# First attention of a two-layer kernel, computed on raw transposed columns

### What is the reference?

```python
xn = _layernorm(x, axis=-1)                       # (x - mean) * rstd, no affine part
# first attention, applied to h = xn; H = 8 heads of HD = 16
fl = (h @ Wl.T).reshape(b, n, H, HD).transpose(0, 2, 1, 3)
fr = (h @ Wr.T).reshape(b, n, H, HD).transpose(0, 2, 1, 3)
sl = jnp.einsum('bhnd,d->bhn', _leaky(fl), att_l[0])      # _leaky: x if x > 0 else 0.01 x
sr = jnp.einsum('bhnd,d->bhn', _leaky(fr), att_r[0])
score = (sl[:, :, :, None] + sr[:, :, None, :]) / TEMPER
p = jax.nn.softmax(score, axis=-1)
ctx = jnp.einsum('bhnm,bhmd->bhnd', p, fr)
h_sa = ctx.transpose(0, 2, 1, 3).reshape(b, n, d)
y = h + h_sa @ Wf.T
# then a layernorm of y with gamma and beta; the result, the input x
# and the feed-forward part of xn are added up
```

### Which lines change?

The program receives a second, transposed copy `h_t` of the input, and the attention vectors as a 128 x 16 matrix. The mean is taken out of the weights (`wc`, each weight minus the mean over the input features) instead of out of the tokens. The raw transposed columns, 512 tokens at a time, are multiplied by `wc`; ScalarE writes 0.01 times the product, VectorE the maximum of both; eight products with 8 columns each give the scores, which are multiplied by rstd afterwards. Token statistics and the quantisation of the feed-forward weights are placed between these steps on VectorE. For the context, raw rows of `x` are the stationary side of a product with 8 columns of exponentials times rstd. The result (features x heads of a sequence) is then projected by the right weights, masked to its own head, multiplied by Wf, and laid out block-diagonally in `g_bd`. One product of 512 columns with the turned row factors gives the attention result of four tiles; VectorE adds the raw tile times rstd. The mean of the token is left out of that sum, since the layernorm behind it takes it away. The rounds are written out without hardware loops, in two blocks instead of four.

```diff
+        xT = sba("xT", [P, TOK])
+        w_lr = sba("w_lr", [P, 2 * D])
+        wc = sba("wc", [P, 2 * D])
+        att_sb = sba("att_sb", [P, 2 * H0])
+        wf = sba("wf", [P, D])
+        part_of = sba("part_of", [P, P])
+        mask = sba("mask", [P, H0])
+        lk = [sba(f"lk{j}", [P, 2 * BANK]) for j in range(2)]
+        s_all = sba("s_all", [P, NT * 2 * H0])
...
+                def load_xT(c):
+                    w = TOK // TCH
+                    sp.dma_start(xT[:, c * w:(c + 1) * w], h_t[:, c * w:(c + 1) * w]).then_inc(chunk_in[c], 16)
+
+                def load_x(c):
+                    step = NT // XCH
+                    sp.dma_start(x[:, c * step * D:(c + 1) * step * D].rearrange("p (t d) -> p t d", d=D),
+                                 h[c * step * P:(c + 1) * step * P, :].rearrange("(t p) d -> p t d", p=P))\
+                      .then_inc(chunk_in[TCH + c], 16)
+
+                sp.dma_start(w_lr[:, :], w_lr_t).then_inc(lr_loaded, 16)
+                sp.dma_start(att_sb[:, :], att).then_inc(lr_loaded, 16)
+                load_xT(0)
+                load_x(0)
+                load_xT(1)
...
+                dve.wait_ge(wm_ready, 1)
+                dve.tensor_tensor(wc[:, :], w_lr[:, :], bank[6][:, 0:2 * D], ALU.subtract).then_inc(wc_ready, 1)
+                quant = fp4_steps(dve, w_nat[:, :], w_amax[:, :], w_scale[:, :], w_inv[:, :], wq_t1[:, :],
+                                  wq_t2[:, :], w_nat[:, :], WC // BLK)
+                for p in range(PR):
+                    dve.wait_ge(low_ready, p + 1)
+                    dve.tensor_tensor(lk[p % 2][:, :], lk[p % 2][:, :], banks[:, p % 2 * 2 * BANK:(p % 2 + 1) * 2 * BANK],
+                                      ALU.max).then_inc(leaky_ready, 1)
+                    if 2 <= p < 10:
+                        dve.wait_ge(chunk_in[TCH + (p - 2) * XCH // 8], 16)
+                        for t in range((p - 2) * NT // 8, (p - 1) * NT // 8):
+                            prep.mark(dve.bn_stats(stats[:, t * 6:(t + 1) * 6], x[:, t * D:(t + 1) * D]))
+                    if p == 10:
+                        ln_finish(dve, prep, var_ready, std_ready, 1)
+                        dve.wait_ge(fp4_loaded, 48)
+                    if p > 10:
+                        for f in quant[(p - 11) * 2:(p - 10) * 2]:
+                            dve.wait_ge(prep.sem, prep.value())
+                            prep.mark(f())
...
+                for p in range(PR):
+                    act.wait_ge(fT_ready, p + 1)
+                    if p > 1:
+                        act.wait_ge(scored, p - 1)
+                    act.activation(lk[p % 2][:, :], banks[:, p % 2 * 2 * BANK:(p % 2 + 1) * 2 * BANK], ACT.Copy,
+                                   scale=0.01).then_inc(low_ready, 1)
+                    if p == 10:
+                        act.wait_ge(consts_ready, 4)
+                        ln_sqrt(act, var_ready, std_ready, 1)
...
+                def features(p):
+                    pe.wait_ge(chunk_in[p * TCH // PR], 16)
+                    if p > 1:
+                        pe.wait_ge(leaky_ready, p - 1)
+                    for s in range(2):
+                        mm = pe.matmul(bank[p % 2 * 2 + s][:, :], wc[:, s * D:(s + 1) * D], xT[:, p * 2 * S:(p + 1) * 2 * S],
+                                       start=True, stop=True)
+                    mm.then_inc(fT_ready, 1)
+
+                def scores(p):
+                    pe.wait_ge(leaky_ready, p + 1)
+                    for t in range(4):
+                        for s in range(2):
+                            o = (p % 8 * 4 + t) * 2 * H0 + s * H0
+                            mm = pe.matmul(bank[4 + p // 8][:, o:o + H0], lk[p % 2][:, s * BANK + t * P:s * BANK + (t + 1) * P],
+                                           att_sb[:, s * H0:(s + 1) * H0], start=True, stop=True)
+                    mm.then_inc(scored, 1)
+
+                pe.wait_ge(lr_loaded, 32)
                 pe.wait_ge(consts_ready, 1)
-                pe.wait_ge(prep.sem, 10)
+                pe.matmul(bank[6][:, 0:2 * D], part_of[:, :], w_lr[:, :], start=True, stop=True).then_inc(wm_ready, 1)
+                pe.wait_ge(wc_ready, 1)
+                features(0)
+                for p in range(1, PR):
+                    features(p)
+                    scores(p - 1)
+                scores(PR - 1)
...
+        def place_g(half, i, copy):
+
+            o = g_bd[HW * i:HW * (i + 1), half * 4 * BANK:(half + 1) * 4 * BANK].rearrange("p (g c) -> p g c", c=BANK)
+            v = bank[half][HW * i:HW * (i + 1), :].rearrange("p (g c) -> p g c", c=P)
+            copy(o[:, :, i * P:(i + 1) * P], v).then_inc(g_low if i < 2 else g_high, 1)
...
+                def context(half):
+                    for b in range(half * HB0, (half + 1) * HB0):
+                        for k in range(2):
+                            t = 2 * b + k
+                            mm = pe.matmul(bank[XE_BANKS[half]][:, b * H0:(b + 1) * H0], x[:, t * D:(t + 1) * D],
+                                           e_scaled[:, t * H0:(t + 1) * H0], start=(k == 0), stop=(k == 1))
+                    mm.then_inc(xe_ready, 1)
+
+                def turn_w(half):
+                    for k in range(2):
+                        for i in range(4):
+                            o = (k * NG + half * 4 + i) * P
+                            mm = pe.transpose(bank[W_BANKS[half][k]][:, i * P:(i + 1) * P], w_all[:, o:o + P], ident[:, :])
+                        mm.then_inc(turned_w, 1)
+
+                def project(half):
+                    pe.wait_ge(xe_copied, half + 1)
+                    pe.matmul(bank[CTX_BANKS[half]][:, half * P:(half + 1) * P], wc[:, D:2 * D], x_e[:, half * P:(half + 1) * P],
+                              start=True, stop=True).then_inc(ctx_ready, 1)
+
+                def by_head(half):
+                    pe.wait_ge(ctx_masked, half + 1)
+                    for i in range(4):
+                        o = (half * 4 + i) * P
+                        mm = pe.matmul(bank[half][:, i * P:(i + 1) * P], ctx_m[:, o:o + P], wf[:, :], start=True, stop=True)
+                    mm.then_inc(g_ready, 1)
+
+                def spread(half):
+                    pe.wait_ge(turned_w_copied, 2 * half + 2)
+                    pe.wait_ge(g_low, (half + 1) * 2)
+                    pe.wait_ge(g_high, (half + 1) * 2)
+                    for g in range(half * 4, half * 4 + 4):
+                        for k in range(2):
+                            u = 2 * g + k
+                            if u >= len(FH_BANKS):
+                                pe.wait_ge(att_sum, u - len(FH_BANKS) + 1)
+                            pe.matmul(bank[FH_BANKS[u % 4]][:, :], wT[:, (k * NG + g) * P:(k * NG + g + 1) * P],
+                                      g_bd[:, g * BANK:(g + 1) * BANK], start=True, stop=True).then_inc(fh_ready, 1)
...
+                context(0)
+                pe.wait_ge(wT_copied, 3)
+                context(1)
+                project(0)
+                project(1)
+                pe.wait_ge(w_ready, 1)
+                turn_w(0)
+                by_head(0)
+                pe.wait_ge(xe_copied, 2)
+                turn_w(1)
+                by_head(1)
+                spread(0)
+                spread(1)
...
+                sc_v = s_all[:, :].rearrange("p (t c) -> p t c", c=2 * H0)
+                for c in range(2):
+                    t0, n = c * NT // 2, NT // 2
+                    smx.mark(dve.tensor_tensor(sc_v[:, t0:t0 + n, :], bank[4 + c][:, :].rearrange("p (t c) -> p t c", c=2 * H0),
+                                               rstd[:, t0:t0 + n].unsqueeze(2).broadcast_to((P, n, 2 * H0)), ALU.mult))
...
+                dve.tensor_tensor(e_scaled[:, :].rearrange("p (t h) -> p t h", h=H0),
+                                  e_all[:, :].rearrange("p (t h) -> p t h", h=H0),
+                                  rstd[:, :].unsqueeze(2).broadcast_to((P, NT, H0)), ALU.mult).then_inc(e_ready, 1)
...
+                for half in range(2):
+                    dve.wait_ge(ctx_ready, half + 1)
+                    n = HB0
+                    dve.tensor_tensor(ctx_m[:, half * n * HW:(half + 1) * n * HW].rearrange("p (b w) -> p b w", w=HW)[:, :, 0:H0],
+                                      by_batch(bank[CTX_BANKS[half]][:, half * P:(half + 1) * P]),
+                                      mask[:, :].unsqueeze(1).broadcast_to((P, n, H0)), ALU.mult).then_inc(ctx_masked, 1)
+                for half in range(2):
+                    dve.wait_ge(g_ready, half + 1)
+                    dve.wait_ge(spaces_zeroed, 3)
+                    for i in range(2):
+                        place_g(half, i, lambda o, v: dve.tensor_copy(o, v))
+                for u in range(2 * NG + 1):
+                    if u < 2 * NG:
+                        g, k = u // 2, u % 2
+                        dve.wait_ge(fh_ready, u + 1)
+                        for i in range(4):
```

(211 more changed lines are left out.)

190 lines of the change are left out of this document (19 added, 171 removed).

### What did one profiled run look like?

How to read it: one execution, slowest core, us unless ns; L and a number is a source line. 1 busy time by engine, 2 the same in 40 slices (tenths; PEclk the granted TensorE clock), 3 DMA queues, 4 the chain that set the end, 5 groups by cost and what they waited for, 6 DMA issues and landing times.

```text
span 1783.3 us, 42862 instructions
## 1 busy us (share of the span) xinstructions
PE 1390.3 (78%) x10963; PEld 1130.6 (63%) x10964; DVE 1341.9 (75%) x4299; ACT 759.8 (43%) x1574; POOL 935.1 (52%) x1292
## 2 busy tenths in 40 slices
PE   2556556566656438888999999999999999999976
PEld 1435434444446425566888888888888888888864
DVE  7888889999994757777767776767777767777758
ACT  2331233333323228887444444444444444444445
POOL 0452266666661067763555555555555555555545
PEclk9776878788875559999999999999999999999998
DMA  4000000000002035556655555665555665556666
GB/s 117 0 0 0 1 0 0 0 0 0 0 1 81 0 78 96 102 94 128 134 144 130 133 136 134 126 143 135 133 134 136 127 140 138 133 130 139 129 145 233
DMA packets 144755, 161.72 MB, mean 91 GB/s; under 512 B 16049, under 2 KB 95857, under 8 KB 144529
## 3 DMA queue, kind: packets, MB, share of 16 engines
q1 hardware_dynamic: 135888, 142.64, 35.7%
q0 software_dynamic: 8768, 18.11, 3.7%
HBM read 124.76 MB, written 35.94 MB: 90 GB/s over the span
## 4 chain that ended last, share of the span: by engine, by line
PE 44%; DVE 9%; issue 6%; ACT 3%; DMA 2%; DVEq 1%; SPq 0%; POOL 0%; ACTq 0%; POOLq 0%
PE bank L1424 14%; PE bank L1446 8%; PE bank L1454 6%; PE bank L1431 5%; PE bank L1484 5%; DVE sc L1722 3%; PE bank L1403 2%; DVE hh L1642 2%; ACT sc L1554 1%; PE bank L1469 1%; PE bank L1407 1%; ACT pt L1548 1%; PE bank L1473 1%; DMA wdm<-moe_slot_rows 1%; DMA kst<-qk_parts 1%
## 5 line engine op out<-in xcount | busy, mean ns | idle before, releaser
L1779 POOL TENSOR_SCALAR sc<-sc,rmx 128x256 f32<-128x256 f32 x768 | 383.4, 508 | 407.4 <-DVE rmx L1722 404.1
L1722 DVE CUSTOM_DVE_ANT_0 sc<-bank,decay 128x256 f32<-128x256 f32 x1024 | 387.7, 420 | 262.5 <-PE bank L1484 258.5
L1548 ACT ACTIVATE pt<-bank 128x512 f32<-128x512 f32 x512 | 304.8, 595 | 246.7 <-PE bank L1446 236.4
L1446 PE MATMUL bank<-ident,sc 128*128 128x128 f32 x2048 | 315.8, 276 | 7.5 <-POOL sc L1779 5.8
L1424 PE MATMUL bank<-yx,wst 128*128 128x128 f32 x2208 | 276.2, 278 | 5.6 <-DVE yx L1679 5.6
L1424 PEld LDWEIGHTS bank<-yx,wst 128*128 128x128 f32 x2208 | 259.0, 192 | 23.8 <-DVE yx L1678 10.2
L1446 PEld LDWEIGHTS bank<-ident,sc 128*128 128x128 f32 x2048 | 241.3, 142 | 25.6 <-ACT pt L1548 8.5
L1484 PE MATMUL bank<-kst,qst 96*128 96x256 bf16 x1024 | 199.9, 277 | 26.8 <-DMA kst<-qk_parts 16.0
L833 PE MATMUL bank<-wgu,f_xqT 128*128 128x352 f32 x256 | 116.0, 613 | 85.8 <-DVE f_hq L652 85.3
L1543 ACT ACTIVATE hh<-bank 128x512 f32<-128x512 f32 x138 | 82.5, 598 | 235.2 <-PE bank L1424 235.2
L1431 PE MATMUL bank<-wdm,hh 128*128 x1104 | 150.5, 280 | 8.8 <-issue 8.8
(11 more groups left out here) (259 smaller groups left out, 2333.0 us busy)
## 6 DMA issues: line engine op xcount, KB each, us to landing
wst<-in_w_gate_t_dram SPq DMA_DIRECT2D x141, 256.0 KB, 2.9
wst<-in_w_up_t_dram SPq DMA_DIRECT2D x141, 256.0 KB, 3.8
qk_parts<-qkp SPq DMA_DIRECT2D x32, 384.0 KB
qst<-qk_parts SPq DMA_DIRECT2D x192, 64.0 KB
kst<-qk_parts SPq DMA_DIRECT2D x192, 64.0 KB
xr<-moe_x_rows SPq DMA_DIRECT2D x144, 65.0 KB, 3.0
y<-moe_slot_rows SPq DMA_DIRECT2D x8, 512.0 KB, 17.2
out_dram<-x SPq DMA_DIRECT2D x7, 512.0 KB, 3.3
```

Of the source, the lines that this page charges most:

```text
L1446: mm = pe.transpose(T_BANK[u % 2][:, c * S + i * P:c * S + (i + 1) * P], sc[u % 4][:, i * S + c * P:i * S + (c + 1) * P], ident[:, :])
L1548: act.activation(pt[u % (2 * HG)][:, :], T_BANK[u % 2][:, :], ACT.Exp, scale=-1.0).then_inc(exped, 1)
L1722: ins = dve.tensor_tensor_reduce(sc[s % 4][:, i * S:(i + 1) * S], S_BANK[s % 2][:, i * S:(i + 1) * S], decay[:, i * S:(i + 1) * S], 1.0, - ...
L1779: pool.tensor_scalar(sc[s % 4][:, i * S:(i + 1) * S], sc[s % 4][:, i * S:(i + 1) * S], -1.0, rmx[:, q:q + 1], ALU.mult, ALU.add).then_inc( ...
```

### How fast was the old version?

| quantity | before |
|---|---|
| time, median of 3 (lowest to highest) | 1791.43 us (1789.82 to 1801.75) |
| profiled execution: its own time / its span | 1785.7 us / 1783.3 us |
| TensorE matmul busy (PE) | 1390.3 us, 78% of the span |
| VectorE busy (DVE) | 1341.9 us, 75% |
| ScalarE busy (ACT) | 759.8 us, 43% |
| GpSimd busy (POOL) | 935.1 us, 52% |
| 0 to 200 us: PE / DVE / ACT / POOL busy | 104.35 / 164.71 / 57.23 / 65.44 us |
| granted TensorE clock in 0-50, 50-100, 100-150, 150-200 us | 0.97, 0.77, 0.70, 0.87 |

### What was expected?

The prediction took the kernel as bound stage by stage, the change acting only in the first 212 us. Softmax 46 us earlier, 5 us taken back in the second part: 41 us less, 1751 us, range 1728 to 1781.

### Faster or slower?

New time over old: 0.963, so faster.

| quantity | before | after |
|---|---|---|
| time, median (lowest to highest) | 1790.62 us (1784.64 to 1801.75) | 1722.70 us (1721.95 to 1730.17) |
| ratio after / before, 95% interval | | 0.963 (0.9598 to 0.9662) |
| span of the profiled execution | 1783.3 us | 1720.4 us |
| softmax block begins | 134.46 us | 67.20 us |
| feed-forward part begins | 211.62 us | 145.51 us |

The kernel is 68 us faster by the medians. In the traces the feed-forward part begins 211.62 - 145.51 = 66.1 us earlier, and the unchanged remainder, 3.2 us longer, takes a little back. The gain lies wholly ahead of the softmax: 134.46 - 67.20 = 67.3 us. From there to the feed-forward part it was 77.2 us before and is 78.3 us after.

What follows compares the result with a forecast made beforehand.

Steps and rivals of the forecast that it cites:

- the start moves forward: Start of the score stage: no wait for statistics before the first product; 10 us allowed for loading and mean removal.
- The round of 512 tokens: Score stage: a round takes 7.5 us at half clock, 3.8 at full; at about 0.8, 4.7 us, 75 us for 16.
- There no engine is full: First 212 us of the kernel before: no engine fully busy, four engines passing every pair of tiles around from 34.3 us.
- The route to slower: Scores stay at half clock to 133 us, serial context chain takes 90 us, ending near 1802 us; slower by over 1%: 0.05.
- The context products at half clock: After the first 9 us of softmax: 64 narrow products keep the clock at 0.50 and take about 27 us.
- The second part: Softmax start to end of forming and projecting the context: 80 to 84 us against 78, so 5 us taken back.
- The final tiles: End of the second part: 64 tiles, each needing two VectorE passes of about 0.28 us, 36 us.

### Why was the prediction right in direction and too small?

Main cause, outright: the path to the softmax became 67.3 us shorter (134.46 to 67.20 us). The score stage starts 28.5 us earlier (5.74 instead of 34.27 us), because the new products do not wait for the token statistics. It is also 38.7 us shorter (61.5 instead of 100.2 us), because TensorE hardly waits for any other engine (busy for 59.90 of 61.50 us, against 56.28 of 100.10 us before) and ran at the full clock. Both were tested. With the token statistics and the quantisation of the feed-forward weights put back ahead of the rounds, the first attention ended 35.4 us later. With only TensorE's order changed, so that each round's score products came directly behind its own wide products and TensorE paused 2.37 us in each of 16 rounds, the granted clock was 0.50 in most of the stage. The first attention then ended 87.7 us later, 21.6 us later than before the change. These two numbers do not add up to the gain: they undo different things, and the second is larger than the gain. What the removed copies and transposes, the unrolled loops and the fewer barriers are worth each by itself was not tested.

- **That the start moves forward** was right. The forecast allowed 10 us for loading and removal of the mean; the first wide product (512 columns) started at 5.74 us, against 34.27 us for the old stage.
- **The round of 512 tokens, "about 0.8 for the mixed stream, 4.7 us a round, 75 us"**, is the step that failed. Measured were 1.00, 3.50 us and, over 16 rounds, 56 us: 19 us of the missing 21 up to the softmax, which began at 67.2 us and not at 88. The unit prices were nearly right: 3.8 us had been worked out for a round at full clock, and 7.5 us for one at half clock, where the products of the reordered rounds, mostly at half clock, took 112.7 / 16 = 7.0 us. The 0.8 was taken over from the old stage, where TensorE was busy for 9.86 of 20 us; the new order keeps it busy almost without a pause. The profile before gave no sure sign of the level. From 850 to 900 us TensorE was busy for 48.22 of 50 us at 1.00. From 570 to 580 us it was busy for all of 10 us at 0.50, with 8-column products and products of 128 columns in turn. No stretch of it ran 8-column and 512-column products in turn.
- **"There no engine is full"**, said of the old stage, passed over VectorE, which was busy for 18.80 us from 80 to 100 us. With the product by the attention vectors on GpSimd left out of the kernel before, the old stage was 27.4 us shorter: a leaky step on VectorE took 692 instead of 1071 ns, a normalisation 342 instead of 573 ns. The new score path has no step on GpSimd and no normalisation at all. So up to 27 of the 38.7 us by which the stage became shorter may be this hindrance. That is an attribution by a test on the old kernel; in the new one TensorE sets the round, so the two do not simply add.
- **The route to slower** was priced with the scores at half clock and the context chain at 90 us, which would have ended near 1802 us. The reordered rounds took 1807.5 us, but that they come close is chance: their softmax began at 154.6 us and not at 133 us, as pauses were added to the half clock, and from there to the feed-forward part they took 78.6 us and not 90 us. What it does show is that half clock was only one reordering away.
- **The context products at half clock**, 27 us for 64 of them, were right: 27.48 us. That the low clock comes with the 8 columns was shown by streaming 128 of them instead, which took 16.2 us and ended the first attention 11.4 us earlier.
- **The second part, 80 to 84 us**, came out at 78.3 us, so 1 us was lost there and not 5. The final tiles were over-priced: two passes of 0.28 us each were counted, but consecutive passes overlap, and one sum and one statistics pass for four tiles took 1.81 us from start to start (116.59 to 118.40 us), 29 us for all 64 tiles and not 36. The softmax up to the first context product took 11.7 us where 9 were allowed, which took back a part of that.

The forecast gained 41 us in its sum and the traces 66 us; the median of 1722.7 us lies 5 us under the range. Of the missing 25 us, 19 are the one clock, 4 the second part, and the rest start and end of the score stage.

### What carries over to other kernels?

Price a TensorE stage at both clocks, and take the clock from a stretch with the same pauses and the same product widths, not from the stage that is being replaced; where no such stretch exists, the level is open. Order products so that another round's independent work stands between a product and its dependent one: here a score stage of 61.5 us became one of 148.9 us without that. Where a stream of very narrow products holds the clock down, streaming more columns can be quicker than streaming few. A step given to GpSimd is not free for VectorE: here it lengthened VectorE's other steps by 24.5 us, about as much as 32 leaky steps of the same 128 x 512 shape took on an undisturbed VectorE (22.2 us). Whether VectorE would have done better with the step in its own hands was not tested.

### What did the runs show of the hardware?

**The clock.** The 64 context products kept TensorE busy for all of 27.5 us at a granted 0.50; with 128 columns each, behind the same softmax, the stretch took 16.2 us at 0.89. In the score rounds a clock of 1.00 held almost without a pause; with pauses of 2.37 us in rounds of about 9 us it was 0.50 in most of the stage and 0.54 on average. A lower busy share does not always go with a lower clock: in the last loop of the old first attention TensorE was busy for 7.44 of 10 us at 1.00, with products of 128 columns, and in the reordered rounds for 7.63 of 10 us at 0.50. The Trainium skill, "TensorE: Matmul & The Clock Gate", section "What's actually happening", says that the default state is throttled and that activity releases the throttle, and lists busy as the state of 2.4 GHz. The reordered rounds beside the unchanged ones agree with that (0.50 against 1.00); the context stream does not, as it was busy all the time and stayed at 0.50, and there the measurement decides.

The clock of the same rounds can differ between kernels. In the kernel with the wider context products the rounds are as in the kernel after, but four of the wide records at 52.57 us took 3.36 us instead of 1.96 us, and the softmax began 1.4 us later.

**The clock column at the very start.** From 0 to 10 us every kernel shows 1.00, but the first eight records of wide products took 6.25 us in the kernel after, while four took 1.96 us later: for most of them durations of the lower level, beside a column that says full. In the kernel after the column shows 1.00 from the start to 65 us, so it never shows the rise. That the rounds ran at the full clock rests on the durations: from 13.66 us on four wide records took 1.96 us, where four took 3.76 us at a granted 0.50 when the order was changed. In these traces the column before its first change has to be checked against durations.

**VectorE beside GpSimd.** With GpSimd multiplying by the attention vectors in the kernel before, VectorE's leaky step took 1071 instead of 692 ns, a normalisation 573 instead of 342 ns, and a reduction 673 against 680 ns. In the kernel after, two copies of 256 columns took 2.49 us beside a GpSimd memset of 3.51 us, where they took 0.49 us in the kernel before, with GpSimd idle. The Trainium skill, "SBUF — State Buffer", section "Who interferes with whom", says that GpSimd and VectorE share a port pair: operations of VectorE with two SBUF inputs contend with GpSimd's reads, copies and tensor-scalar operations can contend with GpSimd, and reductions never do. All four cases of these runs agree with it: leaky step, normalisation and copy grew longer, the reduction did not.
